# Weight loads relaid to 128 partitions, and a new order of the set-up, in a two-layer perceiver kernel

## The diff under test

The joined-weight loads go from 96 to 128 partitions: the first 128 of the 192 rows are one pass, and the other 64 rows come for two heads in one block of 128 partitions, multiplied with a `qr_rest` that has zeros for the other head. Loads are issued in another order: two joined parts, x, the turns table, the first context, the identities, then the other two joined parts, wkr and all of wq, the placing of the first keys, and only then the second context and the output weights. TensorE turns x between the two halves of `join_qr`, turns the first keys before the query jobs, and runs products on constants (8, 11, 4 and 3 of them) at four places. VectorE takes the copies of the first two query jobs, and GpSimd the rotation products of the second context.

```diff
@@ -23,8 +23,6 @@
 B = BATCHES // CORES
 L, DC = 1601, 64
 H = 16
-DQ = 192
-QK = DQ // 2
 TOK = B * S
 GT = TOK // P
 KT = -(-L // P)
@@ -59,13 +57,13 @@
 LAST_INVERT_U, LAST_NORM_U, HALF_NORM_U = (10, 12), 14, 19
 HALF_OUT_U, HALF_ADD_U = 22, 24
 
-SETUP = (("job", 0), ("job", 1), ("turn_job", 0), ("turn", 0), ("turn_job", 1), ("queries", 0), ("job", 2), ("max", 0), ("max", 1), ("queries", 1),
+SETUP = (("turn", 0), ("job", 0), ("job", 1), ("turn_job", 0), ("turn_job", 1), ("queries", 0), ("job", 2), ("max", 0), ("max", 1), ("queries", 1),
          ("max", 2), ("job", 3), ("max", 3), ("turn_job", 2), ("max", 4), ("turn_job", 3), ("max", 5), ("queries", 2), ("max", 6), ("max", 7),
          ("queries", 3), ("max", 8), ("max", 9), ("out", 0), ("max", 10), ("out", 1), ("max", 11), ("turn", 1), ("max", 12), ("out", 2), ("max", 13),
          ("max", 14), ("out", 3), ("max", 15))
 LOWS_MAX = (3, 7, 9)
 MAXES = 2 * QT
-WARM_UPS = 9
+WARM_UPS = (8, 11, 4, 3)
 MAX_U = (3, 4, 5, 7, 8, 9, 11, 12, 13, 15, 16, 17, 19, 20, 21, 22)
 INVERT_MAX, NORM_MAX = (6, 8), 10
 POOL_ADDS = 8
@@ -283,8 +281,6 @@
         turned_area = Region(nc, ctx, "turned_area", 2 * TOK)
         y_cols = turned_area.cut(2, TOK)
         turned_area.reset()
-        warm_up = turned_area.cut(BANK, dt=F16)
-        turned_area.reset()
         att_row = [turned_area.cut(D) for _ in range(2)]
         mixed = sb("mixed", [P, HH, 2, S])
         maxes = sb("maxes", [P, QT, 2])
@@ -314,7 +310,8 @@
         shared = Region(nc, ctx, "shared", 2 * H * D + 2 * H * DC)
         wq = shared.cut(H, D)
         rows_at = shared.at
-        qk = [shared.cut(2, H // 4, DC + P) for _ in range(4)]
+        qk = [shared.cut(H // 4 * (DC + P) + 2 * P) for _ in range(4)]
+        qr_rest = shared.cut(HH, 2, DC)
         shared.at = rows_at
         query_rows = shared.cut(H // 2, D)
         shared.reset()
@@ -382,6 +379,8 @@
 
         queries_area = Region(nc, ctx, "queries_area", 2 * HH * 2 * DC)
         to_query = queries_area.cut(2, HH, 2, DC)
+        queries_area.reset()
+        warm_up = queries_area.cut(BANK, dt=F16)
         queries_area.reset()
         y = queries_area.cut(GT, D)
         y_t = [queries_area.cut(2, P) for _ in range(GT)]
@@ -607,7 +606,7 @@
 
             def load_query_weights(n):
 
-                sp.dma_start(qk[n][0:QK, :, :, :], a["qk"][n, :, :, :, :]).then_inc(weights_in[n], 16)
+                sp.dma_start(qk[n], a["qk"][n, :, :]).then_inc(weights_in[n], 16)
 
             def load_wq(n):
                 heads = slice(H // 4 * n, H // 4 * n + H // 4)
@@ -619,24 +618,25 @@
                 sp.wait_ge(keys_copied, turned_parts(n))
                 sp.dma_start(k_one[n][0:DC, 0:L], k_both[n][DC:P, 0:L]).then_inc(keys_placed, 16)
 
-            for n in range(4):
-                load_query_weights(n)
-                if n == 1:
-                    sp.dma_start(x_res[:, :, :], a["x"].rearrange("(t p) d -> p t d", p=P)).then_inc(x_in, 16)
-            sp.dma_start(q_both_wkr(q_both), a["wkr"]).then_inc(wkr_in, 16)
+            for e in range(2):
+                sp.dma_start(qr_rest[DC * e:DC * e + DC, :, e, :], a["qr_rest"][e, :, :, :]).then_inc(weights_in[0], 16)
+            load_query_weights(0)
+            load_query_weights(1)
+            sp.dma_start(x_res[:, :, :], a["x"].rearrange("(t p) d -> p t d", p=P)).then_inc(x_in, 16)
             sp.dma_start(turns, a["turns"]).then_inc(turns_in, 16)
             load_keys(0)
             sp.dma_start(ident[:, :], a["ident"]).then_inc(ident_in, 16)
             sp.dma_start(ident16[:, :], a["ident16"]).then_inc(ident_in, 16)
-            load_wq(0)
-            load_wq(1)
+            load_query_weights(2)
+            load_query_weights(3)
+            sp.dma_start(q_both_wkr(q_both), a["wkr"]).then_inc(wkr_in, 16)
+            for n in range(4):
+                load_wq(n)
+            place_keys(0)
             load_keys(1)
-            load_wq(2)
-            load_wq(3)
             sp.dma_start(wkv, a["wkv"]).then_inc(out_weights_in, 16)
             for name in JOIN_FIRST:
                 sp.dma_start(own[name][tuple(slice(None) for _ in own[name].shape)], a[name]).then_inc(join_first_in, 16)
-            place_keys(0)
             sp.dma_start(wo[:, :, :], a["wo"]).then_inc(out_weights_in, 16)
             load_keys(2)
             load_keys(3)
@@ -738,6 +738,8 @@
                     pool.tensor_tensor(wide_k[t][c], xk[:, c, 2 * t:2 * t + 2, :].unsqueeze(2).broadcast_to([P, 2, HPC, S]),
                                        own["head_mask"][:, :].unsqueeze(1).unsqueeze(3).broadcast_to([P, 2, HPC, S]), ALU.mult).then_inc(wide_placed, 1)
 
+            pool.memset(qr_rest[0:DC, :, 1, :], 0.0)
+            pool.memset(qr_rest[DC:P, :, 0, :], 0.0)
             for b in range(B):
                 last = pool.memset(raw[b][DC:P, FULL_T, :], 0.0)
             last.then_inc(rest_made, 1)
@@ -748,6 +750,8 @@
             last.then_inc(rest_made, 1)
 
             pool.wait_ge(rest_made, 2)
+            pool.wait_ge(turns_in, 16)
+            rope_products(pool, 1)
             rope_sum(pool, 1)
             key_lows(pool, 1)
             for n in range(2, B):
@@ -982,16 +986,14 @@
             act.preload_act_table_set(EXP_LN)
             act.wait_ge(ones_made, 2)
             job(0)
-            job(1)
             invert_deviation(act, ln0_steps, 0, mv[:, :, :], root[:, :], eps[:, :])
-            job(2)
-            job(3)
 
             act.wait_ge(cols_ready, 1)
             act.activation(y_cols, bank[S0].rearrange("p (c t) -> p c t", c=2), ACT.Copy).then_inc(cols_copied, 1)
             key_highs(0)
-            job(TO_QUERY)
-            job(TO_QUERY + 1)
+            job(1)
+            job(2)
+            job(3)
             copy_keys(0)
             query_copy(0)
             query_copy(1)
@@ -1018,6 +1020,11 @@
 
         @block.vector
         def _(dve):
+            def query_rows_copy(n):
+
+                dve.wait_ge(job_ready, TO_QUERY + n + 1)
+                dve.tensor_copy(query_rows[:, 2 * n:2 * n + 2, :], bank[JOB_BANK[TO_QUERY + n]].rearrange("p (h d) -> p h d", d=D)).then_inc(job_copied, 1)
+
             def copy_to_query(n):
 
                 dve.wait_ge(to_query_turned, n + 1)
@@ -1298,7 +1305,8 @@
             rope_products(dve, 0)
             rope_sum(dve, 0)
             key_lows(dve, 0)
-            rope_products(dve, 1)
+            query_rows_copy(0)
+            query_rows_copy(1)
             copy_to_query(0)
             copy_to_query(1)
             query_lows(0)
@@ -1336,16 +1344,28 @@
             def both_rows(e):
                 return slice(DC * e, DC * e + DC)
 
+            def warm(n):
+                for _ in range(WARM_UPS[n]):
+                    pe.matmul(bank[W], warm_up[:, 0:P], warm_up, start=True, stop=True)
+
             def join_qr(n):
 
                 for i in range(4):
-                    if i % 2 == 0:
-
-                        pe.wait_ge(weights_in[2 * n + i // 2], 16)
-                    for c in range(2):
-                        for e in range(2):
-                            pair = qk[2 * n + i // 2][0:QK, c, 2 * (i % 2) + e, :]
-                            last = pe.matmul(bank[JOB_BANK[n]][both_rows(e), P * i:P * i + P], pair[:, 0:DC], pair[:, DC:DC + P], start=(c == 0), stop=(c == 1))
+                    part, j = 2 * n + i // 2, i % 2
+                    if j == 0:
+
+                        pe.wait_ge(weights_in[part], 48 if part == 0 else 16)
+                        if part == 0:
+                            pe.wait_ge(rest_made, 1)
+                    firsts = qk[part][:, 0:H // 4 * (DC + P)].rearrange("p (h c) -> p h c", c=DC + P)
+                    rest = qk[part][:, H // 4 * (DC + P):].rearrange("p (j k) -> p j k", k=P)
+                    out = bank[JOB_BANK[n]]
+                    for e in range(2):
+                        pe.matmul(out[both_rows(e), P * i:P * i + P], firsts[:, 2 * j + e, 0:DC], firsts[:, 2 * j + e, DC:DC + P], start=True, stop=False)
+                    for e in range(2):
+                        last = pe.matmul(out[both_rows(e), P * i:P * i + P], qr_rest[:, 2 * part + j, e, :], rest[:, j, :], start=False, stop=True)
+                    if n == 1 and i == 1:
+                        warm(3)
                 last.then_inc(job_ready, 1)
 
             def join_kr(wkr):
@@ -1795,11 +1815,9 @@
 
 
             pe.wait_ge(ones_made, 1)
-            for _ in range(WARM_UPS):
-                pe.matmul(bank[W], warm_up[:, 0:P], warm_up, start=True, stop=True)
+            warm(0)
             join_qr(0)
-            join_qr(1)
-            join_kr(wkr)
+            warm(1)
 
             pe.wait_ge(ident_in, 32)
             pe.wait_ge(rows_ready, 1)
@@ -1807,6 +1825,9 @@
                 for t in range(GT):
                     last = pe.transpose(bank[S0][:, TOK * c + P * t:TOK * c + P * t + P], y_first[:, t, P * c:P * c + P], ident[:, :])
```

(9 more changed lines are left out.)

## The program it belongs to

```python
q_hk = (layernorm(x) @ Wq.T).reshape(b, s, H, K)          # x 32x64x256, H = 16, K = 128
q_big = jnp.einsum('bshk,hkq->bshq', q_hk, w_kc_q)        # q = 192
kv_rope = kv_c * cos[None] + _rotate_half(kv_c) * sin[None]   # kv_c = ctx_512, 32x1601x64
q_r = jnp.einsum('bshq,hqr->bhsr', q_big, W_qr)           # r = 64
k_r = jnp.einsum('bld,hdr->bhlr', kv_rope, W_kr)
scores = jnp.einsum('bhsr,bhlr->bhsl', q_r, k_r)
attn = jax.nn.softmax(scores, axis=-1)
ctx_c = jnp.einsum('bhsl,bld->bhsd', attn, kv_rope)
ctx_lat = jnp.einsum('bhsd,hkd->bshk', ctx_c, w_kc_kv)
out = ctx_lat.reshape(b, s, H * K) @ Wo.T
```

## Baseline

| | us |
|---|---|
| median of 3 runs | 268.52 (264.75 to 277.44) |
| span of the profiled execution, slowest core | 263.1 |
| spans of the eight cores | 258.6 to 263.1 |
| TensorE busy | 245.4 (93%) |
| VectorE busy | 162.7 (62%) |
| ScalarE busy | 124.4 (47%) |
| GpSimd busy | 107.4 (41%) |

### Its profile

One profiled execution on the slowest core, in us unless ns is written; L12 is line 12 of the kernel. 1 busy time (PEld: TensorE's weight loads), 2 busy tenths in 40 slices (PEclk: granted clock), 3 DMA queues, 4 the chain that ended last, 5 costly groups with the idle time before them and its releaser, 6 DMA issues.

```text
span 263.1 us, 4289 instructions; the slowest of 8 cores (258.6 to 263.1 us)
## 1 busy us (share of the span) xinstructions
PE 245.4 (93%) x1683; PEld 139.4 (53%) x1683; DVE 162.7 (62%) x263; ACT 124.4 (47%) x246; POOL 107.4 (41%) x68
## 2 busy tenths in 40 slices
PE   7599899999999999999999999999997898789895
PEld 3486554544443444444446544655876486365443
DVE  0146479657649787687873966878454736563253
ACT  1015442684466645575442765645523563343330
POOL 9001128959960899119999510000042006003232
PEclk9856999999999999999999999999999999998888
DMA  7999998696001000199700000000000000000001
GB/s 187 253 314 300 317 299 170 167 287 156 2 1 31 2 0 2 26 284 314 233 2 0 0 2 1 0 2 1 0 2 0 0 2 0 0 2 0 1 0 40
DMA packets 8379, 22.40 MB, mean 85 GB/s; under 512 B 2384, under 2 KB 3928, under 8 KB 7720
## 3 DMA queue, kind: packets, MB, share of 16 engines
q1 hardware_dynamic: 8360, 22.14, 29.8%
HBM read 19.48 MB, written 0.26 MB: 75 GB/s over the span
## 4 chain that ended last, share of the span: by engine, by line
PE 83%; DMA 6%; ACT 4%; DVE 4%; issue 1%; SPq 1%; DVEq 0%
PE v_bank L1509 13%; PE s_bank L1488 9%; PE s_bank L1494 8%; PE m_bank L1458 6%; PE v_bank L1523 4%; DMA shared<-in_qk 4%; PE m_bank L1775 4%; PE w_bank L1554 2%; DMA keys<-keys 2%; PE m_bank L1461 2%; PE m_bank L1374 1%; PE m_bank L1679 1%; PE m_bank L1360 1%; PE w_bank L1543 1%; PE w_bank L1700 1%; PE m_bank L1700 1%
## 5 line engine op out<-in xcount | busy, mean ns | idle before, releaser
L1040 DVE TENSOR_REDUCE maxes<-m_bank 128x1 f32<-128x801 f32 (+1 forms) x64 | 61.7, 986 | 26.3 <-PE m_bank L1458 21.7
L707 POOL TENSOR_TENSOR shared<-shared 128x1024 f32<-128x1024 f32 x24 | 57.0, 2377 | 27.2 <-ACT shared L842 24.2
L842 ACT ACTIVATE shared<-s_bank 128x512 f32<-128x512 f32 (+1 forms) x78 | 45.5, 597 | 39.3 <-PE s_bank L1494 39.3
L1488 PE MATMUL s_bank<-q_both,keys 128*64 128x512 f16 (+1 forms) x200 | 40.4, 385 | 0.8 <-ACT shared L844 0.5
L1509 PE MATMUL v_bank<-shared,kv_area 128*64 128x512 f32 (+1 forms) x156 | 40.1, 593 | 0.0
L1494 PE MATMUL s_bank<-q_shift,keys 65*64 65x512 f16 (+1 forms) x200 | 39.9, 381 | 0.0
L717 POOL TENSOR_TENSOR x_res<-x_res,turned_area 128x256 f32<-128x256 f32 x4 | 3.8, 952 | 80.4 <-DVE queries_area L210 80.4
L1458 PE MATMUL m_bank<-keys,q_both 128*64 128x512 f16 x192 | 24.4, 334 | 0.0
L1488 PEld LDWEIGHTS s_bank<-q_both,keys 128*64 128x64 f16 (+1 forms) x200 | 11.6, 108 | 24.2 <-issue 10.9
L1092 DVE TENSOR_TENSOR shared<-shared 128x512 f32<-128x512 f32 (+1 forms) x24 | 16.5, 689 | 6.5 <-ACT shared L844 5.5
L1494 PEld LDWEIGHTS s_bank<-q_shift,keys 65*64 65x64 f16 (+1 forms) x200 | 11.7, 109 | 13.5 <-issue 10.7
(11 more groups left out here) (305 smaller groups left out, 388.4 us busy)
## 6 DMA issues: line engine op xcount, KB each, us to landing
wo<-in_wo SPq DMA_DIRECT2D x2, 2048.0 KB, 9.9
shared<-in_qk SPq DMA_DIRECT2D x4, 576.0 KB, 7.8
shared<-in_wq SPq DMA_DIRECT2D x4, 512.0 KB, 15.0
rope<-in_w SPq DMA_DIRECT2D x2, 1024.0 KB, 9.8
rope<-in_experts SPq DMA_DIRECT2D x1, 2048.0 KB, 17.0
rope<-in_ctx SPq DMA_DIRECT2D x4, 384.0 KB
q_both<-q_hi SPq DMA_DIRECT2D x8, 128.0 KB, 5.6
keys<-keys SPq DMA_DIRECT2D x4, 200.1 KB, 2.7
```

The costliest lines, as they stand in the source:

```text
L707: pool.tensor_tensor(sums[b % 2][:, :, :], before[:, :, :], probs[k % RING][:, :, :], ALU.add).then_inc(sum_added[b % 2], 1)
L842: act.activation(probs[k % RING][0:rows(t), half, :], s_bank[u % 2][0:rows(t), :], ACT.Exp).then_inc(exp_done, 1)
L1040: dve.tensor_reduce(maxes[:, g, part:part + 1], m_bank[k][:, 0:end - first], AX.X, ALU.max).then_inc(max_taken, 1)
L1488: pe.matmul(part, k_both[b][:, keys_at], unit_queries(q_both, b, u), start=True, stop=False)
```

## Forecast, written ahead of the run

The prediction took the set-up's chain of waits, up to the first exponential at about 53.6 us, as the part that changes, with TensorE busy nearly throughout afterwards. 2.3 + 1.9 + about 1.3 = 5.5 us off; 262 us, range 256 to 268.

## Timing with the edit

Slower: a run takes 1.1% more time than it did.

The changed kernel takes 267.45 us (median of 4 runs, 267.09 to 267.71) against 266.82 us (median of 4) for the kernel before; the ratio is 1.0112, with a 95% interval of 1.0083 to 1.0142. Some executions of the kernel before had one die at a lower clock; the ratios here leave such executions out, the medians don't. The forecast was 262 us.

What follows compares the result with a forecast made beforehand.

Steps and rivals of the forecast that it cites:

- The joined weights: Set-up loads: about 0.9 MB more ahead of the last joined part, first join ending at 15.5 to 18 us, not 15.88.
- The clock: Second join and first query jobs: constant products keep the clock, both take about half, some 3.3 us back, one lost again.
- The maxima: VectorE set-up: sixteen row maxima at 0.99 us and query lows pack from about 25 to 45 or 46 us, not 50.7.
- The wait behind the first two: VectorE, after the first two maxima: the 1.93 us wait goes, as first keys are placed ahead of the output weights.
- the better order: Set-up: a term of about 1.3 us of order in the sum of time taken off.
- The forecast's sum: Whole set-up: 2.3 + 1.9 + about 1.3 us of order = 5.5 us off, carried through to the end.
- The output weights: Loads for the output jobs between the maxima: arrive no earlier, jobs may wait a little; no size given.
- The other side: Set-up: clock falls anyway, joined weights 2 us late, output weights stall maxima; 268 us or slightly above, 270; slower 0.07.

## Looking back

### Why the prediction was wrong

**The main cause.** In the new order of loads TensorE comes to some load before it has landed. It waits in a dense stretch of work, its clock falls to half behind the wait, and the one core on which this goes worst sets the time. In the changed kernel the load was the output weights. They landed at 40.1 to 44.5 us on the eight cores (36.6 to 40.3 before); the slowest core waited 2.25 us, the next out job took 1.97 us for 1.08, and the core began its exponentials at 59.1 us, where no core had been later than 54.8 us before. Seven executions with the new order were profiled, as it is or with one or two parts of the change altered. In each the slowest core is one whose clock fell to half between 36 and 62 us; of the 16 cores of two profiled executions with the old order none did so in that stretch.

**Why that load was late.** Up to the first out job the stream of loads had fallen behind. Worked out from the windows of all eight cores, the DMA engines worked 38.9 us of the first 42 before and 35.1 us after, and moved 11.3 and 10.7 MB for each core: 0.6 MB less, some 2 us at the 284 GB/s of the kernel before (an estimate). There are two holes. One is at the start, where the new layout's two loads come first: share 0.26 over 5 us against 0.58. By 20 us the bytes were nearly level again, 4.79 MB against 4.85. The other is at 20 to 27 us, where the queue engine holds all later loads until the first keys have been copied: 0.66 against 1.00. It is the second that delays the output weights. With the old layout back in the changed kernel they landed at 41.8 us on average, as in the changed kernel (41.7); with the keys also placed later they landed at 37.9 us (38.8 before). Yet closing both holes didn't repair the time, still 0.73% (0.22 to 1.23) over the kernel before: two cores then waited 1.85 and 2.05 us for the keys, and the clock fell there. So the lost loading explains which load was late, and not the whole loss.

**The joined weights: the step that failed.** The forecast counted 0.9 MB of new loads ahead of the last part of the joined weights. At the 300 GB/s it quoted that is 3 us. It nevertheless let the later weights eat only one of the 3.3 us that the full clock was to give back, and put the end of the first join (W_qr with w_kc_q) at 15.5 to 18 us. The last part landed at 17.8 us instead of 14.3 (means of the cores), and the join ended at 19.3 to 20.7 us instead of 15.3 to 16.9. So the first query jobs began at 22.4 to 23.9 us instead of 20.2 to 22.0, and, at full clock, ended 0.2 us later than before (24.9 and 24.7 us on average), where 2.3 us earlier was forecast. It is the loads put ahead that did this: with the new layout in the old order the last part landed at 14.9 us, with the old layout in the new order at 18.3.

**The slow start of the stream.** The new layout alone, in the kernel before, made it 0.71% (0.34 to 1.08) slower; the forecast had no term for it. The Trainium skill, "DMA: Bandwidth & Descriptors", section Specifications, asks for transfers of at least 512 bytes for full rate. The page of the changed kernel counts 3440 packets under 512 bytes where there were 2384, and the rate in the first 5 us fell from 155 to 56 GB/s (means over the cores). The trace agrees only in part: for each unit of busy share the engines moved 215 GB/s (56 at a share of 0.26) where they had moved 267 (155 at 0.58), and the larger part of the fall is engines that stood idle. Why they did, no run here shows.

**The clock.** Right: the second join took 1.98 us instead of 3.66, the first jobs 1.95 instead of 3.68. The products on constants, which only keep TensorE busy, run mostly while the weights are on their way, and taking them out brought the first jobs no earlier (22.5 to 24.7 us).

**The maxima.** The sixteen row maxima on VectorE were to run from 25 to 45 or 46 us. They began at 29.3 to 30.7 us (28.7 to 30.5 before). The wait behind the first two was to go, for 1.9 us, and the better order to give 1.3 more. That wait shrank from 1.93 to 0.82 us, and the first keys' transfer from 5.26 to 3.02 us (slowest cores). But two cores had waited only 0.82 us before as well, and with that wait the sixteen took 20.1 us in both kernels. So 1.1 us was to be had on the slowest core, where 3.2 were counted, and 0.7 us in the mean wait of the eight cores.

**The placed queries: a load with no term.** The forecast's sum, 5.5 us off, would have put the first exponential near 48 us. Before it the queries must be placed a second time by DMAs, and the last of these landed at 50.6 to 52.7 us (46.8 to 50.5 before). The four cores that were 0.8 to 2.3 us ahead at the first out job were only 0.4 to 1.1 us ahead at the first exponential. With the output weights issued earlier, TensorE waited up to 1.76 us for the placed queries. The sum has a slip too: 5.5 us off the 268.5 us it began with is 263, and 262 was written.

**The output weights.** The forecast had them arrive no earlier and let the out jobs "wait a little", without a price. They arrived 2.9 us later (41.7 and 38.8 us, means of the cores). The wait itself was 0.95 to 2.25 us on three cores; what had no term was the clock behind it. On the slowest core the stretch from the first out job to the first exponential took 14.5 us, on one that didn't wait 11.5 (41.5 to 53.0 us): 3 us on top of the wait. The Trainium skill, "TensorE: Matmul & The Clock Gate", Part 1, says that a gate sets the clock by how busy TensorE has been, to 1.2 or 2.4 GHz. The out job that took 1.97 us for 1.08 behind the wait agrees with that. Which waits are followed by a fall is not regular: 1.24 us was in the repeat of the changed kernel, and 2.28 us for the keys was not, on one core, when they were placed later.

**The other side.** The forecast's own way to a slower end (weights 2 us late, output weights stalling) is close to what came, and it had a price of 270 us and a chance of 0.07; it had expected the clock to fall in the joins, and it fell 25 us later.

**What stays open.** How the 1.1% splits is only partly shown. The layout alone costs 0.71%, of which the later first exponentials (0.7 us) are the smaller part. Taking the layout out of the changed kernel left 0.52% (-0.01 to 1.05) over the kernel before; with it the kernel was 1.12% (0.83 to 1.42) and 0.96% (0.54 to 1.38) over, so the two costs are not simply added. The rest goes with the order of the loads, whose three variants (keys placed late, output weights early, and old layout with the keys placed late) each moved the wait to another load; none was faster than the kernel before. Nor was a run made that holds the clock up while a core waits, so what the falls cost is read from the traces: 3 us behind the wait on the slowest core. The order of before with the new constants and copies wasn't tried.

### What to carry to other kernels

Where a set-up is fed by loads at a DMA share near 1, add up the bytes that stand ahead of each consumer in the new order and look for places where the issuing engine must wait; a hole in the stream is paid by a load that comes behind it. When TensorE gets faster ahead of a load that doesn't come sooner, it only waits longer there. A wait moved late, into a dense stretch of TensorE work, can cost more than its length, since the clock falls behind it, and in a kernel timed by its slowest core one such core is enough. Look at all cores, not only the profiled slowest: in the repeat of the changed kernel beside the kernel before, the mean span over the cores rose by 1.4 us (259.5 to 260.9), that of the slowest core by 2.6 us (261.0 to 263.6), means of the executions that the ratio compares.

### What the runs showed of the hardware

A wait of TensorE of 1.24 us (the repeat of the changed kernel, core 1) was followed by a granted clock of 0.72 over 12 us, while a wait of 1.31 us for the keys in the kernel before, core 1, was followed by none. The cores of one program receive their loads at quite different times although they issue the same ones: with the keys placed later, two cores waited for them less than 0.7 us, the others from 1.34 to 3.30 us. And in the kernel before, core 0, the second join took 3.68 us for 1.98 while the records show a granted clock of 1.00, so at the start of a program the length of an instruction tells the clock more surely than its record. Late in the program the granted clock can also fall by less than half (mean 0.82 over 239 to 263 us, cores 2 and 3 of the kernel before); these cores took 3.4 us longer from the first exponential to the end than the others.
